# Spacing of the work woven between the steps of a recurrence

### Which function is being tuned?

```python
def step(carry, u):
    sr, si = carry
    r, i = u
    sr = sr * decay + r * 0.1
    si = si * decay + i * 0.1
    nr = jnp.clip(sr * c - si * s, -10.0, 10.0)
    ni = jnp.clip(sr * s + si * c, -10.0, 10.0)
    return ((nr, ni), (nr, ni))
_, (out_r, out_i) = jax.lax.scan(step, init, (real.transpose(1, 0, 2), imag.transpose(1, 0, 2)))
spectral_out = jnp.concatenate([out_r.transpose(1, 0, 2), out_i.transpose(1, 0, 2)], axis=-1)
h = jnp.einsum('bsf,df->bsd', spectral_out, W_from)
x2 = residual + h * 0.1
h = _ln(x2, ln3_g, ln3_b)
h = jax.nn.gelu(jnp.einsum('bsd,ed->bse', h, W_ffn1) + b_ffn1, approximate=False)
y = x2 + (jnp.einsum('bse,de->bsd', h, W_ffn2) + b_ffn2) * 0.1
x = _layernorm(x + y)
...
scores = jnp.einsum('bhqd,bhkd->bhqk', Q, K) / np.sqrt(dk)   # 16 heads, 154 keys
out = jnp.einsum('bhqk,bhkd->bhqd', jax.nn.softmax(scores, axis=-1), V)
x = _layernorm(x + jnp.einsum('bsd,ed->bse', out, Wo) + bo)
```

### Which lines change?

Only gaps between woven pieces change, in steps of the recurrence. For the first six pairs of tiles the products of the recurrence's output ("from") come 8 steps after the chunk's end and not 0, and the transposes of both normalised tiles ("turn") 10 steps after their scaling and not 4; for the last two pairs "from" comes after 4 and "turn" stays at 4. The "up" products are 2 steps apart and not 3, and the sum ahead of the second normalisation comes 10 steps after the last "down" and not 14. In the attention, the first maxima come 24 steps after their scores and not 20, and the inverse of the sums 18 steps after the transposes that it reads and not 10. No instruction is added or removed.

```diff
@@ network_chain
-        beside = (("sum", gap), ("mean", 0), ("square", 0), ("root", 0), ("shift", 7), ("side", 0), ("turn", 4))
+        beside = (("sum", gap), ("mean", 0), ("square", 0), ("root", 0), ("shift", 7), ("side", 0), ("turn", 10 if t < BT - 2 else 4))
...
-    yield 0, ("from", 0, t)
+    yield 8 if t < BT - 2 else 4, ("from", 0, t)
     yield 0, ("from", 1, t)
     yield from norm(1, 10)
     for j in range(8):
-        yield 3, ("up", t, j)
+        yield 2, ("up", t, j)
     yield 3, ("down", 0, t)
     yield 6, ("down", 1, t)
-    yield from norm(2, 14)
+    yield from norm(2, 10)
@@ near_scores
     yield 14, ("n.score", T, 0)
-    yield 20, ("n.top", T, 0)
+    yield 24, ("n.top", T, 0)
     yield 0, ("n.score", T, 1)
@@ near_sums
     yield 24, ("n.mix", T)
     yield 8, ("n.spread", T)
-    yield 10, ("n.normal", T)
+    yield 18, ("n.normal", T)
     yield 0, ("n.back", T)
     yield 4, ("n.out", T)
```

### What does the profiler show before the change?

The page is one execution under the profiler, slowest core; times in us unless marked ns, Lnnn a source line. Parts: engine busy times, 40 slices in busy tenths (PEclk is TensorE's granted clock), DMA queues, the critical chain, the costliest instruction groups (busy, mean ns, idle before and its releaser), DMA issues.

```text
span 2192.1 us, 34748 instructions
## 1 busy us (share of the span) xinstructions
PE 1776.6 (81%) x12793; PEld 1280.0 (58%) x12793; DVE 1464.2 (67%) x4900; ACT 1043.3 (48%) x2547; POOL 486.1 (22%) x554
## 2 busy tenths in 40 slices
PE   3556677767776886899999999999878999998808
PEld 1335556555565344566666766666657999884306
DVE  4787776877733488676767567777735667663695
ACT  2534445544542663455555345555314455543762
POOL 3011101110110012333333333333302333330002
PEclk9667788878986996899999999999989999999959
DMA  5000000000000010100000000000303333310001
GB/s 152 1 0 1 1 1 1 1 1 1 1 1 1 0 39 20 63 1 1 1 1 1 1 1 1 1 1 1 116 12 88 88 78 70 88 30 0 0 0 39
DMA packets 86315, 49.83 MB, mean 23 GB/s; under 512 B 40205, under 2 KB 83905, under 8 KB 85953
## 3 DMA queue, kind: packets, MB, share of 16 engines
q1 hardware_dynamic: 79361, 47.05, 8.3%
q10 hardware_dynamic: 6784, 0.56, 0.3%
HBM read 45.50 MB, written 2.10 MB: 22 GB/s over the span
## 4 chain that ended last, share of the span: by engine, by line
PE 60%; DVE 19%; ACT 10%; issue 3%; POOL 2%; POOLq 0%; DVEq 0%; ACTq 0%
PE PS L1587 6%; PE PS L1614 6%; PE PS L1885 6%; PE PS L1601 5%; DVE nx L709 3%; DVE sq L712 3%; PE PS L1572 3%; PE PS L1562 3%; PE PS L2298 3%; PE PS L763 2%; PE PS L1948 2%; PE PS L769 2%; PE PS L1629 2%; PE PS L1904 2%; PE PS L1554 2%
## 5 line engine op out<-in xcount | busy, mean ns | idle before, releaser
L1741 POOL TENSOR_SCALAR px<-px,crl 128x128 f32<-128x128 f32 (+7 forms) x128 | 226.0, 1766 | 419.0 <-DVE crl L1713 419.0
L1652 ACT ACTIVATE px<-PS,cnm 128x128 f32<-128x128 f32 (+7 forms) x256 | 189.3, 740 | 265.0 <-DVE cnm L1698 258.0
L712 DVE TENSOR_SCALAR sq<-nx 128x4 f32<-128x4 f32 x1024 | 190.3, 186 | 35.0
L709 DVE TENSOR_TENSOR_SCAN nx<-sq 128x6 f32<-128x6 f32 x1024 | 183.9, 180 | 37.3 <-SPq L2365 2.3
L1695 DVE TENSOR_REDUCE cm<-PS 128x1 f32<-128x128 f32 (+6 forms) x224 | 154.2, 689 | 55.4 <-PE PS L1587 54.9
L1601 PE MATMUL PS<-ident,px 128*128 128x128 f32 x1152 | 157.8, 277 | 13.2 <-ACT qT L1640 9.5
L1601 PEld LDWEIGHTS PS<-ident,px 128*128 128x128 f32 x1152 | 129.1, 141 | 60.3 <-issue 34.8
L192 POOL TENSOR_SCALAR rstd<-mv 128x1 f32<-128x1 f32 x88 | 32.4, 369 | 585.1 <-DVE mv L171 585.1
L1587 PE MATMUL PS<-kT,qT 64*128 64x512 f32 (+3 forms) x768 | 158.3, 517 | 4.5 <-ACT px L1652 2.6
L1614 PEld LDWEIGHTS PS<-pT,V 128*64 128x64 f32 x2304 | 124.1, 137 | 63.5 <-issue 34.5
L1614 PE MATMUL PS<-pT,V 128*64 128x128 f32 x2304 | 154.1, 278 | 6.4 <-DVE pT L1706 2.8
(11 more groups left out here) (332 smaller groups left out, 3910.8 us busy)
## 6 DMA issues: line engine op xcount, KB each, us to landing
xbs<-in_fside_Bx16xSxS SPq DMA_DIRECT2D x8, 1232.0 KB, 6.6
fsrc<-in_fside_Bx16xSxS SPq DMA_DIRECT2D x8, 1232.0 KB, 6.7
xmk<-in_mask_Bx16xSxS_bk SPq DMA_DIRECT2D x8, 308.0 KB, 8.3
fsrc<-in_mask_Bx16xSxS_bk SPq DMA_DIRECT2D x8, 308.0 KB, 8.4
X<-in_x SPq DMA_DIRECT2D x1, 2048.0 KB, 11.2
w<-in_L_attn_W_ffn SPq DMA_DIRECT2D x2, 1024.0 KB, 12.5
t<-in_L_ffn_w SPq DMA_DIRECT2D x2, 1024.0 KB, 11.8
out<-xs SPq DMA_DIRECT2D x16, 128.0 KB, 1.7
```

The source lines that it names most:

```text
L709: e.tensor_tensor_scan(k.nx[:, :], d0, d1, 0.0, ALU.mult, ALU.add).then_inc(sem("rec.scan"), 1)
L712: e.tensor_scalar(o, bass.AP(k.nx, 2, [[6, P], [0, 2], [3, 2]]), 10.0, -10.0, ALU.min, ALU.max).then_inc(sem("rec.clip"), 1)
L1652: e.activation(k.px[n % 2][:, h, 0:width], src, ACT.Exp, scale=-1.0, bias=k.cnm[:, n % 4, h:h + 1], accum_out=k.cl[:, n % 4, h:h + 1]).the ...
L1741: e.tensor_scalar(k.px[n % 2][:, 0, 0:width], k.px[n % 2][:, 0, 0:width], k.crl[:, n % 4, 0:1], None, ALU.mult).then_inc(sem("c.normal0"), 1)
```

### How long did it take before?

| | |
|---|---|
| time before, median of 3 | 2191.86 us (2190.87 to 2193.68) |
| profiled execution | 2193.93 us, span 2192.1 us |
| PE busy in the span | 1776.6 us (81%) |
| DVE busy in the span | 1464.2 us (67%) |
| ACT busy in the span | 1043.3 us (48%) |
| first and last scan L709 start at | 62.9 and 612.5 us |
| 200 to 400 us: PE, DVE, ACT busy | 143.90, 151.30, 97.41 us |
| 200 to 400 us: granted TensorE clock | 0.82 |

### Faster or slower?

The kernel needs nearly the same time, 0.25% less.

The kernel after takes 2187.57 us (median of 13 runs, 2186.0 to 2188.78) against 2193.04 us for the kernel before (13 runs, 2190.87 to 2193.68) on the same chips: ratio 0.9975, 95% interval 0.9966 to 0.9983. It is faster by 5.5 us; 41 us was forecast.

The account below looks back on a forecast made before the run. VectorE's serial recurrence was taken to set the pace up to about 612 us. Returned waits of 31 us before inverses and 10 us before maxima sum to 41 us, giving 2151 us, range 2140 to 2172 us.

Parts of the forecast that it names:

- VectorE's recurrence sets the pace, and its waits add up: Up to about 612 us VectorE's serial recurrence was taken to set the pace, any wait in its queue lengthening it directly.
- The second inverse comes 47 steps behind the last 'down' instead of 25: Second tile's inverse in a chunk: some 9 us more for TensorE to clear its queue, against a 5.90 us wait.
- a return of 31 us: VectorE's idle time before the inverses: nearly all of 32.0 us expected back, entered in the sum as 31 us.
- Of the 18.9 us before the maxima about 10 us come back, as the first maxima gain 4 steps: VectorE's wait before the maxima: about 10 of 18.9 us back, second maxima keeping only 6 steps behind their scores.
- 'Down' is held less, and 'from' no longer reaches TensorE before its input: "Up" products mostly ahead of ScalarE's exponentials, so "down" is held less; "from" no longer early at TensorE; no separate size.
- The denser network pushes TensorE's lag onto the second maxima: Both tiles' second maxima: about 6 us more wait in each of six chunks, inverses keeping theirs; about 2228 us.
- the forecast's other side: The strongest way to a slower kernel, through waits at second maxima, about 2228 us; slower was given 0.05.
- The chains still fit their 128 steps: Network and both attention chains fit a chunk's 128 steps, so work left behind the last chunk stays as it was.
- The 0.43 us that the prediction drew from the groups: Time of one recurrence step on VectorE, from busy and idle time of its two instructions over 741 steps.

### Why was the prediction wrong?

**The main cause.** A steady chunk of 128 steps is a loop of a part that VectorE times and a part that TensorE and ScalarE time. The change took 6.7 us off VectorE's part and put 6.8 us on the other. It let the transposes that the second inverse (that of the second of a chunk's two attention tiles) reads slip behind the next tile's query products in TensorE's queue, and their source, the mix of probabilities and values, behind the network's normalisation in ScalarE's, so that from the end of "down" to that inverse 12.6 us go by and not 3.5. With the transposes alone moved 2 steps up, ahead of the query products, the kernel takes 2170.6 us; with the mix of both tiles moved 4 steps up and the transposes with it, ahead of both, 2153.4 us, and VectorE does the same work at the same steps as in the 2187.6 us of the kernel after. Every kernel that ran, with one steady chunk split into its two parts:

| kernel | time, us | transposes against query products | end of "down" to second inverse, us | wait before second inverse, us | T part + V part = chunk, us |
|---|---|---|---|---|---|
| before | 2193.0 | step 68, ahead of 79 | 3.5 | 5.9 | 50.8 + 20.8 = 71.6 |
| after | 2187.6 | 87, behind 86 | 12.6 | 6.9 | 57.6 + 14.1 = 71.7 |
| after, transposes 2 steps up | 2170.6 | 85, ahead of 86 | 8.4 | 2.5 | 54.4 + 14.1 = 68.5 |
| after, mix and transposes 4 steps up | 2153.4 | 83, ahead of 86 | 7.1 | 1.1 | 50.7 + 14.1 = 64.8 |
| after, first maxima at 20 | 2159.0 | 83, ahead of 86 | 4.3 | 1.6 (0 in one of four) | 52.6 + 13.8 = 66.4 |
| before, inverse at 18 | 2170.0 | 76, ahead of 79 | 3.5 | 0.5 | 54.5 + 13.8 = 68.3 |
| the same, first maxima at 24 | 2202.0 | 80, behind 79 | 8.2 | 3.5 | 57.8 + 13.9 = 71.7 |
| before, network's gaps alone | 2195.0 | 75, ahead of 86 | 3.5 | 6.0 (6.9 in every other) | 49.2 + 20.8 = 70.0 (73.3 in every other) |

(T part: from the end of the second maxima of a chunk's first tile to the start of the next inverse of a second tile, timed by TensorE and ScalarE. V part: from there to the end of the next such maxima, timed by VectorE. Both are read from VectorE's timeline in one chunk; the split of 2202 us is from that kernel's shortest execution.)

The order is not the whole of the T part. With the inverse's gap alone changed it grew by 3.7 us with the order kept, 2.4 us of it through a lower granted TensorE clock (0.71 and not 1.00) over the same 29 matmuls. And in the kernel at 2153.4 us 2.4 of the last 3.7 us were won ahead of "down", where the first tile's mix had moved up as well.

**"VectorE's recurrence sets the pace, and its waits add up": half right.** The waits were real, but the pace was a loop through three engines. In the chain of waits of one chunk the scan and the clip have 10.6% and 10.2% of the time before and 6.1% each after; the rest is mostly TensorE and ScalarE. So a wait on VectorE was the visible end of a TensorE and ScalarE path, and it goes only if that path does not grow.

**"The second inverse comes 47 steps behind the last 'down' instead of 25 (counted more exactly, 46 instead of 24), about 9 us more for TensorE to clear its queue": this step failed.** It measured the gap to an early piece of the queue and not to what the inverse reads. The transposes moved from step 68 to 87, so that of the inverse's 27 later steps only 8 lay behind them, and their queue was not just cleared of "down": 1.2 us of the network's transposes with 4.2 us of waiting for ScalarE, and 3.8 us of query products had come in front. From the end of "down" to the inverse took 3.5 us before and 12.6 us after. In place of a return of 31 us came an extra 5.0 us of wait between 200 and 640 us, 3.6 us of it beside the recurrence.

**"Of the 18.9 us before the maxima about 10 us come back, as the first maxima gain 4 steps": failed too.** It became 20.2 us, and those 4 steps were the dear part of the change: with them alone taken back out of it the kernel takes 2159.0 us, 28.6 us less. The first maxima, with 24 steps, waited no more, but the second maxima of the second tile wait 2.3 to 4.9 us; twelve "up" matmuls stand ahead of their products and took 5.2 us, at a granted clock of 0.57 in that stretch.

**"'Down' is held less, and 'from' no longer reaches TensorE before its input": half right.** Between 200 and 600 us TensorE's idle time before "from" fell from 13.9 us to none, but before "down" it rose from 3.4 to 8.6 us, nearly all of it waiting for ScalarE's activation (GELU) of the "up" products.

**"The denser network pushes TensorE's lag onto the second maxima": the forecast's other side had the place wrong.** The network's gaps alone left the steady chunk as it was on average (71.6 against 71.9 us); they cost 10 us in the last chunk, with a wait of 10.8 us before its second inverse, where the transposes stand behind the query products too, and came to 2195.0 us.

**"The chains still fit their 128 steps": right, and beside the point.** The order in which they pass each other was what changed. The size of the gain was there to be had: with the mix 4 steps earlier the kernel reaches 2153.4 us, near the 2151 us that was forecast for the change without that edit.

**Where the 5.5 us come from.** Put in one after the other, the inverse's 8 steps gain 22.5 us, the network's gaps on top of them 11.0 us, and the first maxima's 4 steps lose 28.6 us: a net gain of 4.9 us, close to the 5.5 us measured. Alone, on the kernel before, the network's gaps gained nothing. In time, the two traces differ by 6.6 us. The four steady chunks up to the last one take 287.3 us against 287.7 us, so hardly anything is gained there. At their start the trace after is 1.2 us ahead (252.40 against 253.55 us); its last chunk, whose gaps are other ones, takes 69.0 us against 71.3 us up to the last scan; and from the last scan to the end of the span 2.8 us go, which was not followed further.

The Trainium skill, page "PSUM — Partial Sum Buffer", section "Engine vs sequencer instructions", says that ScalarE's and VectorE's queues are strict first in, first out and that matmuls start and complete in program order. By that rule a ready transpose can't pass the query products ahead of it, and the trace of the kernel after agrees: the copy that the transposes read ended at 522.5 us, and they ran at 526.8 us, behind 3.8 us of query products.

### What carries over to other kernels?

When a wait is to be hidden by moving the consumer later, measure the gap to the producer that it reads and list what now stands ahead of that producer in each queue it passes; a few steps can swap two pieces, and here 2 steps of the transposes were worth 17 us and 4 steps of the mix and the transposes 34 us. Where chains are woven by counts, shifting one chain shifts all that need it, so compare the lists of each engine before and after, not the sums of the gaps. And if a chunk's chain of waits crosses several engines, split the chunk at the points where it changes engine: a gain on one part is one only if the others stay.

### What did the runs show of the hardware?

TensorE's clock made the order dearer. Windows of the kernel after (bounds, length, busy, granted clock, DMA share, GB/s):

```profile
506.00:515.00 9.00, 9.00 (x42) 1.00 0.01 2
515.00:521.00 6.00, 2.40 (x42) 1.00 0.01 3
521.00:527.00 6.00, 4.93 (x21) 0.54 0.00 0
```

After a stretch of 6 us in which it was busy for 2.40 us, TensorE was granted 0.54 of full speed, close to the lower of its two levels, 1.2 GHz. The sixteen query products took 3.78 us there; in the trace with both attention numbers on the kernel before, where TensorE stood still for 2.21 us and not 4.21 ahead of the transposes, the window around them is at 1.00 and the same sixteen took 2.05 us. So in the kernel after the order cost the wait itself and, by this comparison of two traces, 1.7 us more in the work behind it. Elsewhere in the trace of the kernel after the clock came back: from 489 to 495 us TensorE was busy for 5.74 us at a granted clock of 0.57, and from 495 to 506 us it had 1.00. The Trainium skill, page "TensorE: Matmul & The Clock Gate", section "What's actually happening", states that the throttled clock is the default and activity releases it; the trace agrees with both stretches.

The step of the recurrence, two VectorE instructions of 0.17 us that depend on each other, takes 0.41 us from scan to scan where nothing disturbs it. The 0.43 us that the prediction drew from the groups is a mean that holds some longer scans, of up to 0.75 us against a median of 0.17 us. In the kernel before four scans and clips of 0.65 us each, from 484.76 to 487.46 us, run beside additions on GpSimd of 0.7 us each (483.98 to 487.43 us); that GpSimd lengthens them was not tried.
